# The end of a hyperbolic graph layer: lengths by algebra of row sums, one mixing pass, groups of three tiles into the next layer's sums, and masks turned by ScalarE

## The chip, the cores and the metric

The kernel runs on one core of a Trainium2 chip. TensorE multiplies matrices, VectorE and ScalarE do the elementwise work, GpSimd some of it, and the queues of SyncE and GpSimd start transfers. The metric is the device time of one execution, in microseconds. A profile is one execution, taken by the hardware profiler.

## The reference, cut to what matters

Four graph layers run behind one another on `x` (4096 rows of 128) with one adjacency `adj` (4096 x 4096, 0 or 1, about 0.8% ones). They are numbered 0 to 3. After each one its output is added to its input and the rows are normalised. Layer 2 is hyperbolic; `h` are the rows mapped to the ball:

```
a   = sigmoid(left[:, None] + right[None, :]) * adj         # attention, masked
pairwise logmap(h_i, h_j), weighted by a, summed over j     # u_i
h   = proj(expmap(u, h)); x_t = relu(logmap0(h)); out = proj(expmap0(x_t))
```

with `mobius_add(x, y) = ((1 + 2xy + y2) x + (1 - x2) y) / (1 + 2xy + x2 y2)`, `xy`, `x2`, `y2` being dot products of rows. Layer 3 works on the rows `z` that leave layer 2:

```
s   = exp(-(1/r - 1/mu)^2 / (2 sigma^2))   # one number here, r being the same wherever the mask is one
out = (mask @ (z @ W + B)) * s        # mask: one where adj is 0, with the diagonal cleared
```

## The kernel before, in words

The 4096 rows are 32 tiles of 128 rows (`NT`), and 8 chunks of 4 tiles (`NCH`, `KT`). The adjacency lies in SBUF for the whole run as one byte per pair, 0 or 64 (`adjT`, seen as bytes `adjU`); as an 8-bit float 64 is 2.0. Each engine has one program, written in one function, and runs it in order; semaphores, named in one list, join them. `link` on VectorE lets the next instruction wait for the one before; `tt`, `ts`, `stt` and `rec` are linked operations, mostly on `S(name)`, a 128x32 array with one value for each row. `act_do` asks ScalarE for a function and waits; `rsqrt` asks for `Ln` and `Exp` and refines the result with three operations.

**Factor stage of layer 2** (L1754 to L1771 on VectorE, L1118 to L1138 on ScalarE, L811 on TensorE): the factors of all pairs in 72 turns. `scores` (L1733) makes the row values of the attention on VectorE between the first pair of turns and the second.

**Attention loop** (128 turns, 16 for each chunk of destinations): ScalarE makes two sigmoids (L1166), VectorE multiplies them by the factors (`weigh`, L1812) and by the adjacency (`mask2`, L1820), TensorE adds them up over the sources (L858) and transposes some factors (L836). ScalarE copies the sums of a chunk out of PSUM during the next one (`copy2`); the sums of the last chunk stay there.

**End of layer 2** (L1827 to L1886): VectorE waits for the last matmuls, takes dot products of rows (L1283), scales the rows (L1264, ScalarE helps at L928), mixes them tile by tile (L1313), and does so twice, with row operations, square roots and tanh (L899) between; then it rectifies, measures lengths again, loads the layer's input `x` back from DRAM, adds (L1306), takes statistics (L1346) and normalises (L1374, with ScalarE, L931). `scale_weights3` prepares layer 3's weights on the way.

**Layer 3**: all 32 tiles are transposed (L600), copied by ScalarE in two halves (L940), and projected (L610). VectorE turns the adjacency of chunk 0 into a mask (`masks`, L1892, then four clears of the diagonal, L1895), splits the projected rows into two f16 parts (`split_h`, L1264, L1907), and TensorE sums chunk 0 (L873). VectorE then turns chunk 1, and in each later chunk `c` the mask of chunk `c + 2` ahead of the rows of chunk `c` (`rows3`). ScalarE copies one half of each chunk's sums (L1206).

Of the kernel before, what the change touches and what calls it, by code (L numbers as in the profile page):

```python
# [22 lines left out]
F16 = mybir.dt.float16  # L23
# [56 lines left out]
def gnn_stack(nc, x, adj, beta, W1, b1, W2, b2, W3, b3, hW, hb, att_wl, att_wr, att_b,  # L80
# [16 lines left out]
    with ctx:  # L97
# [40 lines left out]
        def S(name):  # L138

            name = {"rho": "c1", "half_ln": "c2", "z": "u", "ln_n": "xb", "mm": "sc_i", "ff": "sc_j", "atn": "b",  # L140
                    "alpha": "m", "beta": "yy", "rs": "rstd"}.get(name, name)
            if name not in used:
                used[name] = len(used)
                assert len(used) <= NS, name
            return scal[:, used[name], :]
# [87 lines left out]
        mrows = area(24 * KW, 14 * KW).rearrange("p (t f) -> p t f", f=D)  # L233
# [18 lines left out]
        def m_tile(t):  # L252

            k = t - (NT - KT)
            return mrows[:, t, :] if k < 0 else out2(NCH - 1)[:, k // 2, k % 2, 0:D]

        hs3 = area(0, 16 * KW, F16).rearrange("p (t s f) -> p t s f", s=2, f=D)
        W3s, B3s, hscale, absw, srow3 = (X2[:, k * P:(k + 1) * P] for k in range(5))
        st3 = X2[:, 9 * P:9 * P + 6 * NT].rearrange("p (t k) -> p t k", k=6)
        low3 = [X2[:, (12 + 4 * b) * P:(16 + 4 * b) * P].rearrange("p (k f) -> p k f", f=D) for b in range(2)]  # L260

        def sums3(c, part):
# [38 lines left out]
            "o2_copied", "m_read",  # L301
# [52 lines left out]
        BETA, NABS, ATTB, MU, SIG, S0, T0, T1, T2, NEGQ, BETAS = range(11)  # L354
# [11 lines left out]
        def _(sp):  # L366
# [156 lines left out]
            sp.wait_ge(s["m_read"], 1)  # L523
            sp.dma_start(W3s, W).then_inc(s["weights3_loaded"], 16)
            sp.dma_start(B3s, B.partition_broadcast(P)).then_inc(s["weights3_loaded"], 16)
            serve(lambda: sp.dma_start(T[:, :], x_d))
# [55 lines left out]
        def _(pe):  # L582
# [280 lines left out]
            ask_wait()  # L863
            nc.tensor.matmul(PS[:, 0, 0:P], ones[:, :], absw, start=True, stop=True).then_inc(s["pe_answered"], 1)
            ask_wait()
            to_columns(lambda t: A[:, t, :])
            project(W3s)
# [11 lines left out]
            for c in range(NCH):  # L879
                pe.wait_ge(s["mask_ready"], c + 1)  # L880
                if c >= 2:
                    pe.wait_ge(s["agg3_free"], c - 1)
                for J in range(NT):
                    if c == 0 and J % KT == 0:
                        pe.wait_ge(s["part_ready"], max(J // KT + 1, 2))
                    last = sum3(c, J)
                last.then_inc(s["agg3_ready"], 1)
# [3 lines left out]
        def _(act):  # L891
# [284 lines left out]

            nc.scalar.preload_act_table_set("sigmoid_and_others")
            for n in range(NCH * NP):
                sigmoids(n)
                if n % NP == 4 and n >= NP:  # L1180
                    copy2(n // NP - 1)

            scaled(A, Th, "g")
            trailing_squares("ss", A, range(NT))
            sqrt("ss")
            fn(S("y0"), S("y1"), ACT.Tanh)
            scaled(R, Th, "c1")
            trailing_squares("ss", R, range(NT - DQ))
            sqrt("ss")
            fn(S("y1"), S("y0"), ACT.Ln, bias=1.0)  # L1190
            fn(S("y2"), S("y0"), ACT.Ln, scale=-1.0, bias=1.0)
            squares("ss", R)
            sqrt("ss")
            fn(S("y0"), S("y1"), ACT.Tanh)
            sqrt("var")
            normalise()
            columns_copy()
# [28 lines left out]
        def _(dve):  # L1226
# [321 lines left out]
            def bias_point():  # L1548

                dve.wait_ge(s["weights2_loaded"], 16 * 7)  # L1550
                link(V.memset(par[:, NEGQ:NEGQ + 1], -0.25))
                for k, (c_, v) in enumerate(((T0, hbB), (T1, wlB), (T2, wrB))):
# [58 lines left out]
            def scale_weights3():  # L1611

                dve.wait_ge(s["weights3_loaded"], 32)
                stt(absw, W3s, -1.0, W3s, ALU.mult, ALU.max)
                pe_do()
                stt(absw, B3s, -1.0, B3s, ALU.mult, ALU.max)
                stt(hscale, PS[:, 0, 0:P], X_MAX, absw, ALU.mult, ALU.add)
                ts(hscale, hscale, 1.0 / HS, ALU.mult, TINY_BOUND, ALU.max)
                link(V.tensor_copy(srow3, hscale))
                rec(hscale, hscale)  # L1620
                tt(W3s, W3s, hscale, ALU.mult)
                tt(B3s, B3s, hscale, ALU.mult)

# [22 lines left out]
            tt(S("ss"), S("ss"), S("rstd"), ALU.mult)  # L1646
            ts(S("ss"), S("ss"), TINY_SQ, ALU.max)
# [85 lines left out]
            def scores():  # L1733
# [12 lines left out]
                dve.sem_inc(s["scores_ready"], 1)  # L1746

# [76 lines left out]
            for n in range(NCH * NP):  # L1824
                if n + 1 < NCH * NP:
                    weigh(n + 1)
                mask2(n)  # L1827
            dve.wait_ge(s["o2_copied"], NCH - 1)
            dve.wait_ge(s["c_used"], NCH * NP + NW)
            link(V.tensor_copy(S("u")[:, NT - KT:NT].rearrange("p (b k) -> p b k", k=2), out2(NCH - 1)[:, :, :, D]))  # L1830

            ts(S("ib"), S("b"), 0.5 / EDGE8, ALU.mult)
            dots("xy", tiles(Th), m_tile, scratch=R)
            tt(S("xy"), S("xy"), S("b"), ALU.mult)
            stt(S("g"), S("xy"), 2.0, S("u"), ALU.mult, ALU.subtract)
            tt(S("g"), S("g"), S("ib"), ALU.mult)
            scaled(A, Th, "g")
            by_tiles_squared(tiles(A), m_tile, "ib", tiles(A))
            dve.sem_inc(s["m_read"], 1)
            dots("xy", tiles(Th), tiles(A), scratch=R)  # L1840
            act_join()
            link(V.tensor_copy(S("at"), S("ss")))
            clip_norm(S("n"), "ss")
            ts(S("y2"), S("b"), EPS, ALU.max)
            rec(S("y2"), S("y2"))
            tt(S("y1"), S("y2"), S("n"), ALU.mult)
            act_do()
            rec(S("gb"), S("n"))
            tt(S("gb"), S("gb"), S("y0"), ALU.mult)
            tt(S("yy"), S("gb"), S("gb"), ALU.mult)  # L1850
            tt(S("yy"), S("yy"), S("at"), ALU.mult)
            tt(S("xy"), S("xy"), S("b"), ALU.mult)
            tt(S("xy"), S("xy"), S("gb"), ALU.mult)
            add_weights(S("x2"), S("xy"), S("yy"), S("c1"), S("c2"))
            tt(S("c2"), S("c2"), S("gb"), ALU.mult)
            tt(S("c1"), S("c1"), S("b"), ALU.mult)
            scaled(R, Th, "c1")
            dma_do(False)
            by_tiles_squared(tiles(R), tiles(A), "c2", tiles(R))
            dots("ss", tiles(R), tiles(R), first=NT - DQ)  # L1860
            act_join()
            clip_norm(S("n"), "ss")
            radius(S("f"), S("n"))
            tt(S("m"), S("n"), S("f"), ALU.mult)
            ts(S("m"), S("m"), EPS, ALU.max)
            artanh(S("at"), S("m"))
            rec(S("g"), S("m"))
            tt(S("g"), S("g"), S("at"), ALU.mult)
            tt(S("g"), S("g"), S("f"), ALU.mult)
            ts(R, R, 0.0, ALU.max)  # L1870
            squares("ss", R)
            tt(S("ss"), S("ss"), S("g"), ALU.mult)
            tt(S("ss"), S("ss"), S("g"), ALU.mult)
            clip_norm(S("n"), "ss")
            link(V.tensor_copy(S("y1"), S("n")))
            act_do()
            rec(S("y1"), S("n"))
            tt(S("g"), S("g"), S("y1"), ALU.mult)
            tt(S("g"), S("g"), S("y0"), ALU.mult)
            ts(S("n"), S("y0"), EPS, ALU.max)  # L1880
            radius(S("f"), S("n"))
            tt(S("g"), S("g"), S("f"), ALU.mult)
            scale_weights3()
            dve.wait_ge(s["dma_answered"], 16 * n_dma[0])
            by_tiles(tiles(R), tiles(R), "g", tiles(Trow))
            layer_norm()  # L1886


            def masks(c):

                m = adjU[:, :, bass.ds(c * CH, CH)]
                link(V.tensor_scalar(m, m, 0.5 * EDGE8, EDGE8, ALU.is_lt, ALU.mult))  # L1892
                for k in range(KT):
                    d = adjU[:, bass.ds(c * KT + k, 1), bass.ds(c * CH + k * P, P)]
                    ins = V.tensor_tensor(d, d, not_i[:, :].unsqueeze(1), ALU.mult)  # L1895
                ins.then_inc(s["mask_ready"], 1)

            pe_ask()
            masks(0)
            restf = X2[:, 5 * P:9 * P].rearrange("p (k f) -> p k f", f=P)  # L1900
            Bb = B3s.unsqueeze(1).to_broadcast([P, KT, D])

            def split_h(g):

                tt(restf, PSrow[:, g * KT:(g + 1) * KT, :], Bb, ALU.add)
                upper, lower = (hs3[:, g * KT:(g + 1) * KT, q, :] for q in range(2))
                link(V.tensor_copy(upper, restf))  # L1907
                tt(lower, restf, upper, ALU.subtract)
            for g in range(NCH):
                if g % (NCH // 2) == 0:  # L1910
                    dve.wait_ge(s["proj_ready"], 1 + g // (NCH // 2))
                split_h(g)
                dve.sem_inc(s["part_ready"], 1)


# [52 lines left out]
            masks(1)  # L1968
# [32 lines left out]
```

## Time and profile before

| | |
|---|---|
| Median of three runs | 1484.3 us (1482.56 to 1487.16) |
| The profiled execution | 1483.04 us |
| Its span, first to last instruction | 1481.3 us |
| Mean granted clock of TensorE | 0.921 |
| Busy share: TensorE, VectorE, ScalarE, GpSimd | 83%, 80%, 64%, 9% |

The span lies within the execution's own time; 1.7 us are outside it. Shares are means over stages with different limits. A granted clock of 1.00 is 2.4 GHz, 0.50 is 1.2 GHz.

### The profile page before, as it was taken

The page shows a single profiled execution, that of the slowest core. Times are in us where ns is not written, and L with a number is a line of the kernel's source. Part 1 is how long each engine was busy: PE and PEld are TensorE (multiplying, and loading weights), DVE is VectorE, ACT ScalarE, POOL GpSimd, SP SyncE. Part 2 cuts the span into 40 slices and gives each one's busy share as a digit, 9 for nine tenths or more (in the row PEclk, how much of TensorE's full clock was granted, in tenths as well). Part 3 has the DMA queues.
Part 4 walks back from the last instruction along what each step waited for, and adds up shares of the span by engine and source line. Part 5 has one row for each costly group of instructions (what it writes and reads, how often), then busy time and mean ns, then how long its engine had stood idle before and what let it go on. Part 6 is the DMA issues. An engine that isn't in the chain of part 4 may idle for free.

```text
span 1481.3 us, 23558 instructions
## 1 busy us (share of the span) xinstructions
PE 1231.0 (83%) x9247; PEld 916.9 (62%) x9247; DVE 1186.5 (80%) x1934; ACT 953.7 (64%) x1397; POOL 134.3 (9%) x93
## 2 busy tenths in 40 slices
PE   6999999999996899758887887499999994007997
PEld 5777777777775655532222222499999994006886
DVE  5777777787787123678899999799999998899994
ACT  6888888888886111257999999765665663531003
POOL 1000000000000000004445445000000000000000
PEclk9999999999998799969899999699999998558998
DMA  6555555555543000032433346776777671100002
GB/s 174 157 164 158 164 164 163 160 162 164 164 150 100 1 1 1 1 114 85 143 135 135 135 135 198 240 247 225 245 238 242 240 241 31 61 0 1 2 1 58
DMA packets 150508, 192.62 MB, mean 130 GB/s; under 512 B 9525, under 2 KB 121054, under 8 KB 149982
## 3 DMA queue, kind: packets, MB, share of 16 engines
q1 hardware_dynamic: 150206, 190.58, 40.0%
q8 instruction: 73, 1.20, 0.3%
q0 software_dynamic: 192, 0.54, 0.1%
q14 instruction: 37, 0.30, 0.1%
HBM read 147.02 MB, written 44.07 MB: 129 GB/s over the span
## 4 chain that ended last, share of the span: by engine, by line
PE 49%; DVE 25%; ACT 18%; issue 6%; DMA 2%; DVEq 0%; SPq 0%; ACTq 0%
PE PS L686 14%; PE PS L659 10%; PE PS L873 7%; PE PS L710 6%; DVE arena L1820 5%; PE PS L858 5%; DVE arena L1812 4%; ACT arena L1132 4%; ACT arena L1118 4%; ACT PS L1138 4%; ACT PS L1126 2%; PE PS L643 2%; PE PS L728 2%; DVE scal L1264 1%; DVE arena L1445 1%
## 5 line engine op out<-in xcount | busy, mean ns | idle before, releaser
L686 PE MATMUL PS<-A,arena 128*128 128x129 f32 x2048 | 260.5, 280 | 4.6 <-DVE arena L1445 4.6
L858 PE MATMUL PS<-T,arena 128*128 128x129 f32 x2048 | 243.9, 277 | 16.8 <-DVE arena L1820 16.8
L858 PEld LDWEIGHTS PS<-T,arena 128*128 128x128 f32 x2048 | 236.5, 193 | 19.1 <-issue 17.5
L1166 ACT ACTIVATE arena<-arena,scal 128x512 f32<-128x512 f32 x256 | 170.7, 715 | 114.7 <-DVE arena L1812 113.8
L686 PEld LDWEIGHTS PS<-A,arena 128*128 128x128 f32 x2048 | 239.1, 192 | 6.9 <-DVE arena L1445 5.8
L1445 DVE TENSOR_TENSOR arena<-arena,adjT 128x1024 f32<-128x1024 f32 x128 | 156.7, 1224 | 83.3 <-ACT arena L1010 82.9
L811 PE MATMUL PS<-T 128*128 128x512 f32 (+1 forms) x288 | 167.9, 667 | 47.9 <-DVE arena L1754 46.8
L659 PE MATMUL PS<-T 128*128 128x512 f16 x768 | 187.8, 381 | 0.0
L1435 DVE SCALAR_TENSOR_TENSOR arena<-arena,PS 128x1024 f32<-128x1024 f32 x128 | 156.2, 1220 | 20.5 <-PE PS L659 6.5
L1003 ACT ACTIVATE arena<-arena,scal 128x512 f32<-128x512 f32 x256 | 169.2, 710 | 0.7 <-DMA arena<-row_scalar 0.7
L1010 ACT ACTIVATE arena<-arena,par 128x1024 f32<-128x1024 f32 x128 | 159.0, 1242 | 0.3 <-DVE arena L1435 0.3
L1820 DVE TENSOR_TENSOR arena<-arena,adjT 128x1024 f32<-128x1024 f32 x128 | 155.4, 1215 | 0.0
L578 POOL TENSOR_TENSOR arena<-arena 128x1024 f32<-128x1024 f32 x72 | 128.9, 1798 | 177.1 <-DVE arena L1771 120.8
L873 PE MATMUL PS<-arena,adjT 128*128 128x256 f16 x1024 | 113.8, 275 | 11.3 <-DVE adjT L1895 10.7
L1017 ACT CAST adjT<-PS 128x512 uint16<-128x512 f32 x128 | 74.9, 585 | 64.3 <-PE PS L643 64.3
L873 PEld LDWEIGHTS PS<-arena,adjT 128*128 128x128 fp8e4 x1024 | 100.9, 99 | 24.1 <-DVE adjT L1895 11.0
L659 PEld LDWEIGHTS PS<-T 128*128 128x128 f16 x768 | 75.2, 98 | 62.8 <-issue 1.1
L811 PEld LDWEIGHTS PS<-T 128*128 128x128 f32 x288 | 45.3, 198 | 84.2 <-DVE arena L1754 63.3
L710 PE MATMUL PS<-adjT,arena 128*64 128x512 fp8e4 x768 | 90.2, 390 | 4.1 <-DVEq L1580 4.1
L1762 DVE SCALAR_TENSOR_TENSOR PS<-PS,arena 128x1024 f32<-128x1024 f32 x72 | 80.9, 1168 | 15.7 <-ACT PS L1126 15.7
L1754 DVE TENSOR_SCALAR arena<-PS 128x1024 f32<-128x1024 f32 x72 | 83.1, 1155 | 9.2 <-PE PS L812 9.1
L1771 DVE SCALAR_TENSOR_TENSOR arena<-PS,arena 128x1024 f32<-128x1024 f32 x72 | 80.6, 1159 | 12.2 <-ACT PS L1138 10.8
(188 smaller groups left out, 1473.0 us busy)
## 6 DMA issues: line engine op xcount, KB each, us to landing
arena<-in_adj_dram SPq DMA_DIRECT2D x128, 512.0 KB, 3.7
A<-factor SPq DMA_DIRECT2D x128, 512.0 KB, 4.6
factor<-arena SPq DMA_DIRECT2D x136, 256.0 KB, 2.6
arena<-row_scalar SPq DMA_DIRECT2D x14, 256.0 KB, 4.0
A<-in_x_dram SPq DMA_DIRECT2D x4, 512.0 KB, 6.1
x_spill<-A SPq DMA_DIRECT2D x1, 2048.0 KB, 7.2
h_spill<-arena SPq DMA_DIRECT2D x4, 512.0 KB, 4.4
T<-h_spill SPq DMA_DIRECT2D x4, 512.0 KB, 5.1
```

What stands on the lines that cost most here:

```text
L659: last = nc.tensor.matmul(PS[:, 2 * (n % 2) + jj, :], a[:, J * P:(J + 1) * P], b[:, c * CH:(c + 1) * CH], start=(k == 0), stop=(k == 2))
L686: last = nc.tensor.matmul(out_group(c, k), ring[n % NR][:, at:at + P], X1[:, J, :], start=(J == 0 and k in (0, KT - 1)), stop=(J == NT - 1 ...
L710: last = nc.tensor.matmul(PS[side:side + HW, half, :], hs[:, J, :], adjT[:, J, c * CH:(c + 1) * CH], start=(J < 2), stop=(J >= NT - 2))
L811: nc.tensor.matmul(o, T[:, J * P:(J + 1) * P], T[:, start:start + width], start=True, stop=False)
L858: last = nc.tensor.matmul(out2(c)[:, k // 2, k % 2, :], wbuf[n % NW][:, at:at + P], Trow1[:, J, :], start=(J == 0 and k % 2 == 0), stop=(J ...
L873: last = nc.tensor.matmul(PS[:, 2 * (c % 2) + k // 2, (k % 2) * 2 * D:(k % 2 + 1) * 2 * D], adjT[:, J, at:at + P], hs3[:, J, :, :].rearran ...
L1003: ins = nc.scalar.activation(ring[n % NR][:, jj * CH:(jj + 1) * CH], lnn_b[c % 2], ACT.Tanh, scale=0.5, bias=S("half_ln")[:, J:J + 1])
L1010: nc.scalar.activation(ring[n % NR], ring[n % NR], ACT.Exp, scale=par[:, BETAS:BETAS + 1], bias=par[:, NABS:NABS + 1]).then_inc(s["exp_rea ...
L1166: nc.scalar.activation(sig[n % NSIG][:, jj * CH:(jj + 1) * CH], srow[c % 2], ACT.Sigmoid, bias=S("sc_j")[:, J:J + 1]).then_inc(s["sig_read ...
L1435: V.scalar_tensor_tensor(out=ring[n % NR], in0=ring[n % NR], scalar=1.0, in1=PS[:, 2 * (n % 2):2 * (n % 2) + 2, :].rearrange("p b f -> p ( ...
L1445: V.tensor_tensor(e, e, adjU[:, 2 * jp:2 * jp + 2, c * CH:(c + 1) * CH], ALU.mult)\
L1820: V.tensor_tensor(w, w, adjU[:, 2 * jp:2 * jp + 2, c * CH:(c + 1) * CH], ALU.mult)\
```

## The change

1. *Fourteen row operations more in `scores`*, which prepare factors for the end of the layer, and one constant in `bias_point`.
2. *ScalarE turns masks.* In the attention loop, from turn 17 to 79, behind every second turn's sigmoids, one instruction of 128x1024 bytes turns a sixteenth of the adjacency of chunk 0, then chunk 1 (64 minus the value), once that chunk's products are done. VectorE only clears the diagonals later.
3. *The end of layer 2 anew.* VectorE starts on the seven chunks of sums that lie in SBUF. Each row of sums is split into a part along `h` and a rest (`h_dots`, `along`, `perp_rows`); ScalarE squares the rests. Lengths of everything that follows are worked out from those row values, so one pass (`mix_rows`) makes the mixed rows up to a factor. ScalarE rectifies them and sums them and their squares; VectorE takes the dot products with `x`, which is loaded straight into `A` behind the loop. Mean and variance of the added rows follow from those sums. The square roots are `Ln` and `Exp`; ScalarE loads tables ahead of each tanh and after it. Layer 3's weights are loaded within the loop.
4. *Groups of three tiles.* For each of eleven groups, ScalarE and VectorE scale `x`, VectorE adds the mixed rows, TensorE transposes, ScalarE copies, TensorE projects (the bias is a matmul of its own with one row), ScalarE writes the upper f16 part, VectorE the lower, and TensorE adds the group into chunk 0's sums. Chunk 1's sums follow at once.

The diff, cut to its core:

```diff
@@ scores
                 dve.sem_inc(s["scores_ready"], 1)
+                link(V.tensor_copy(S("hx"), S("y0")))
+                tt(S("hh"), S("x2"), S("ib"), ALU.mult)
...
+                tt(S("k1"), S("k1"), S("hx"), ALU.add)
@@ ScalarE, attention loop and behind it
+            def turn_off(c, jp):
+                m = adjU[:, 2 * jp:2 * jp + 2, c * CH:(c + 1) * CH]
+                nc.scalar.activation(m, m, ACT.Identity, scale=-1.0, bias=par[:, EDGE_C:EDGE_C + 1])\
+                    .then_inc(s["turned_off"], 1)
...
+                k = (n - NP) // 2
+                if n >= NP and n % 2 == 1 and k < CHUNKS_BY_ACT * NP:
+                    if k % NP == 0:
+                        act.wait_ge(s["c_ready"], (k // NP + 1) * NP)
+                    turn_off(k // NP, k % NP)
+            nc.scalar.preload_act_table_set("natural_log_exp_and_others")
+            copy2(NCH - 1)
+            for t in range(NMSQ):
+                if t % KT == 0:
+                    act.wait_ge(s["perp_rows"], t // KT + 1)
+                m_square(t)
+            rsqrt("ss")
+            nc.scalar.preload_act_table_set("exp_and_others")
             fn(S("y0"), S("y1"), ACT.Tanh)
+            nc.scalar.preload_act_table_set("natural_log_exp_and_others")
...
@@ VectorE, behind the attention loop
             dve.wait_ge(s["o2_copied"], NCH - 1)
-            dve.wait_ge(s["c_used"], NCH * NP + NW)
-            dots("xy", tiles(Th), m_tile, scratch=R)
-            scaled(A, Th, "g")
-            by_tiles_squared(tiles(A), m_tile, "ib", tiles(A))
-            dots("xy", tiles(Th), tiles(A), scratch=R)
...
-            by_tiles(tiles(R), tiles(R), "g", tiles(Trow))
-            layer_norm()
+            h_dots(0)
+            for g in range(1, NCH - 1):
+                if g == 4:
+                    dve.wait_ge(s["c_used"], NCH * NP - 2 + NW)
+                h_dots(g)
+                along((g - 1) * KT, g * KT)
+                perp_rows(g - 1)
...
+            rsqrt(S("rs"), "ss", [lambda: mix_rows(2), lambda: mix_rows(3)])
...
+            rsqrt(S("rs"), "ss", [lambda: first_masks(0)])
...
+            rsqrt(S("rstd"), "ss", [lambda: first_masks(1)])
...
+            def y_scale(g):
+                t = group(g)[0]
+                V.tensor_scalar(A[:, t, :], A[:, t, :], col("rstd", t), col("shift", t), ALU.mult, ALU.add)\
+                    .then_inc(s["scaled_dve"], 1)
+            def y_rows(g):
+                dve.wait_ge(s["scaled_dve"], g + 1)
+                dve.wait_ge(s["scaled_act"], g + 1)
+                for t in group(g):
+                    ins = V.scalar_tensor_tensor(out=A[:, t, :], in0=mrows[:, t, :], scalar=col("n", t),
+                                                 in1=A[:, t, :], op0=ALU.mult, op1=ALU.add)
+                ins.then_inc(s["norm_ready"], 1)
...
-            masks(1)
             for c in range(NCH):
                 if c + 2 < NCH:
                     masks(c + 2)
@@ TensorE, layer 3
-            to_columns(lambda t: A[:, t, :])
-            project(W3s)
+            def y_project(g):
+                pe.wait_ge(s["ycol_copied"], g + 1)
+                if g == 0:
+                    pe.wait_ge(s["w3_ready"], 1)
+                if g >= 3:
+                    pe.wait_ge(s["part_ready"], g - 2)
+                for i, t in enumerate(group(g)):
+                    o = y_projected(g)[:, i * P:(i + 1) * P]
+                    nc.tensor.matmul(o, tile_T(t), W3s, start=True, stop=False)
+                    last = nc.tensor.matmul(o, ones[0:1, :], B3s[0:1, :], start=False, stop=True)
+                last.then_inc(s["rows3_projected"], 1)
...
+            for i in range(NG + 6):
+                if i < NG:
+                    y_columns(i)
+                if 0 <= i - 2 < NG:
+                    y_project(i - 2)
+                if 0 <= i - 6:
+                    first_sums(i - 6)
+            for c in range(1, NCH):
                 pe.wait_ge(s["mask_ready"], c + 1)
@@ SyncE, behind the attention loop
-            sp.wait_ge(s["m_read"], 1)
+            sp.wait_ge(s["sig_ready"], (NCH - 1) * NT)
             sp.dma_start(W3s, W).then_inc(s["weights3_loaded"], 16)
...
-            serve(lambda: sp.dma_start(T[:, :], x_d))
+            sp.wait_ge(s["tile_weighed"], NCH * NP + NSIG)
+            sp.wait_ge(s["tf_ready"], lower_before(NCH * NP))
+            sp.dma_start(A[:, :, :].rearrange("p t f -> p (t f)"), x_d).then_inc(s["x_back"], 16)
```

## Rows read from the trace of the kernel before

**Rows 1.** Busy us and records of each engine by stage; granted clock, share of DMA engines, GB/s.

```profile
860.00:920.00 60.00, 47.11 (x98) 13.22 (x98) 54.39 (x50) 59.49 (x49) 29.34 (x16) 0.94 0.54 171
...
952.70:1236.80 284.10, 283.21 (x2513) 280.77 (x2514) 282.61 (x249) 166.76 (x259) 0.00 (x0) 1.00 0.69 234
1236.80:1332.70 95.90, 3.57 (x27) 3.09 (x26) 82.96 (x413) 43.53 (x191) 0.00 (x0) 0.54 0.06 24
1332.70:1371.20 38.50, 27.18 (x224) 25.25 (x225) 35.25 (x45) 5.90 (x6) 0.00 (x0) 0.85 0.00 1
1371.20:1470.90 99.70, 99.63 (x896) 88.43 (x896) 82.32 (x105) 16.12 (x38) 0.00 (x0) 0.98 0.07 20
1470.90:1481.30 10.40, 0.00 (x0) 0.00 (x0) 5.72 (x22) 1.64 (x4) 0.00 (x0) 0.63 0.08 25
```

**Rows 2.** Order of time, start and length in us: loop's end, start of chunk 1.

```profile
1234.47 2.35 DVE L1820 TENSOR_TENSOR arena<-arena,adjT 128x1024 f32<-128x1024 f32 x2
...
1239.69 0.16 DVE L1830 COPY scal<-PS 128x4 f32<-128x4 f32 x1 [2.87 <-PE PS L858]
...
1371.20 4.00 PE L873 MATMUL PS<-arena,adjT 128*128 128x256 f16 x20 [10.67 <-DVE adjT L1895]
```

**Rows 3.** Order of time, ScalarE in the attention loop, one line per turn.

```profile
1218.71 1.33 ACT L1166 ACTIVATE arena<-arena,scal 128x512 f32<-128x512 f32 x2 [0.93 <-DVE arena L1812]
...
1220.97 1.33 ACT L1166 ACTIVATE arena<-arena,scal 128x512 f32<-128x512 f32 x2 [0.93 <-DVE arena L1812]
```

**Rows 4.** Costliest groups of the page: busy us, mean ns; idle before.

```profile
L1010 ACT ACTIVATE arena<-arena,par 128x1024 f32<-128x1024 f32 x128 | 159.0, 1242 | 0.3 <-DVE arena L1435 0.3
```

**Rows 5.** Order of time around the scores in the factor stage.

```profile
691.21 2.35 DVE L1771 SCALAR_TENSOR_TENSOR arena<-PS,arena 128x1024 f32<-128x1024 f32 x2 [0.25 <-DVE scal L1267]
...
692.52 1.73 ACT L1126 ACTIVATE PS<-arena 128x1024 f32<-128x1024 f32 x2 [1.41 <-DVE arena L1771]
```

**Rows 6.** VectorE's groups by form, 1236.8 to 1371.1: busy us, mean ns.

```profile
L1892 DVE TENSOR_SCALAR adjT<-adjT 128x16384 uint8<-128x16384 uint8 x3 | 26.1, 8690 | 0.2 <-DVE A L1374 0.2
L1313 DVE SCALAR_TENSOR_TENSOR arena<-A,scal,arena 128x128 f32<-128x128 f32 x32 | 8.5, 346 | 0.9 <-ACT arena L928 0.9
...
L1283 DVE CUSTOM_DVE_ANT_0 arena<-T,A 128x128 f32<-128x128 f32 x32 | 6.9, 285 | 0.2 <-DVE A L1313 0.2
L1346 DVE BATCH_NORM_STATS2 arena<-arena 128x6 f32<-128x128 f32 x32 | 6.3, 276 | 0.0
...
L1273 DVE RECIPROCAL scal<-scal 128x32 f32<-128x32 f32 x12 | 4.2, 353 | 3.3 <-ACT scal L899 3.0
```

**Rows 7.** Order of time: small row operations, one behind another.

```profile
1270.38 1.32 DVE L1264 TENSOR_TENSOR scal<-scal 128x32 f32<-128x32 f32 x6
```

**Rows 8.** ScalarE's groups by form, 1236.8 to 1371.1.

```profile
L899 ACT ACT_TABLE_LOAD x8 | 10.3, 1283 | 0.1
L923 ACT ACTIVATE arena<-A 128x128 f32<-128x128 f32 x32 | 9.4, 296 | 2.3 <-DVE A L1313 2.3
...
L931 ACT ACTIVATE A<-arena,scal 128x128 f32<-128x128 f32 x12 | 4.7, 479 | 1.8 <-DVEq L1372 1.8
```

**Rows 9.** ScalarE's groups by form at layer 2's start, 623 to 638.

```profile
L1066 ACT COPY arena<-PS 128x384 f32<-128x384 f32 x10 | 5.1, 515 | 0.0
```

**Rows 10.** TensorE's groups by form, 1236.8 to 1371.1.

```profile
L873 PE MATMUL PS<-arena,adjT 128*128 128x256 f16 x128 | 14.1, 273 | 0.6 <-DVEq L1913 0.6
L610 PE MATMUL PS<-arena,T 128*128 128x128 f32 x64 | 7.4, 276 | 0.0
L600 PE MATMUL PS<-ident,A 128*128 128x128 f32 x32 | 5.8, 367 | 26.8 <-DVEq L1247 26.8
```

**Rows 11.** TensorE by stretch: length, busy us, records, granted clock, DMA share, GB/s.

```profile
628.00:630.00 2.00, 2.00 (x20) 1.00 0.00 0
1336.00:1337.00 1.00, 1.00 (x6) 0.50 0.00 0
1337.00:1338.00 1.00, 1.00 (x11) 0.97 0.00 0
```

## What the change should do to the time

> **What bounds the kernel now.** I read the busy time by stage first [rows 1]. In the factor stage ScalarE is the full engine (59.5 of 60 us). In layer 2's attention loop TensorE and VectorE are both full (283.2 and 282.6 of 284.1 us) and ScalarE is not (166.8). The end of layer 2, 1236.8 to 1332.7, belongs to VectorE (83.0 of 95.9 us) with TensorE nearly still. Layer 3 is TensorE's again (99.6 of 99.7), and 10.4 us of last sums and stores follow. The order of time gives the three edges I need [rows 2]: VectorE's last loop product ends at 1236.82 (1234.47 + 2.35), but its next work waits 2.87 us for the last matmuls; and chunk 1 of layer 3 starts at 1371.20, after TensorE stood still 10.67 us for the mask of that chunk. So of the 134 us from 1236.8 to 1371.2 VectorE sets almost all, and everything behind 1371.2 only follows. The sum below asks when chunk 1's sums can start, and what the stages before lose for it.
>
> **Before the end stage: two small losses.** *ScalarE turns the masks of chunks 0 and 1.* That is 32 new instructions of 128x1024 bytes, one behind every second turn from turn 17 to 79. ScalarE works two turns of 1.33 us in each two periods of 2.26 us and idles 0.93 per turn for VectorE [rows 3], so 1.86 us per pair is free. No row has bytes in and out on ScalarE; the nearest of this size is the f32 one, 1.24 us [rows 4]. I take that: it fits, and costs nothing in the steady state. From below it could not gain (VectorE and TensorE are full); from above, 1.86 us is where it starts to cost. The first one waits for VectorE's sixteenth mask product, and ScalarE's next sigmoids queue behind it. VectorE does two products per 2.26 us period, 1.13 each; the sixteenth mask product is three of them behind the product that frees ScalarE, and the product that needs the next sigmoids is five behind: 3.4 us of wait plus 1.24 and 1.33 of work against 5.7, so 0.3 us once.
>
> *Fourteen more row operations in `scores`.* They stand between the first factor products and the third, and there ScalarE already waits 1.41 us for VectorE's product [rows 5]. One small operation behind another takes 0.22 us (six in 1.32) and a reciprocal 0.17 more [rows 6, 7]: 11 x 0.22 + 3 x 0.39 = 3.6 us. ScalarE, full from there on [rows 1], cannot win it back. Bounds: 0 if a buffered turn hid it, 3.6 if all lands. I take 3.6, since the wait named in the row is already open. The one extra constant in `bias_point` is below 0.1 us.
>
> **The end stage, on VectorE from 1236.82.** The wait for the last matmuls goes: the first seven chunks of sums already lie in SBUF, and the last is copied by ScalarE while VectorE works on the others. The passes that leave VectorE's path are the two scalings ahead of a mix, the rectification of all rows, the statistics of 20 of 32 tiles, and the third mix and the normalisation, which move into the groups. What remains, at 0.216 us for a dot product of a tile, 0.266 for a tile pass, 0.197 for statistics of a tile [rows 6]:
> 1. Up to the perpendicular rows: 34 dots 7.3, 32 tile passes 8.5, eight small operations 1.8, nine hand-overs of some 0.1 (the longest one shown is 0.25 [rows 5]) 0.9: 18.5, to 1255.3. ScalarE's 30 squares at 0.294 [rows 8] run behind each group and end 0.7 us after the last one, covered by two dots and eight row operations.
> 2. To the mixing factor: 37 small operations 8.1, two reciprocals 0.3, four on 128x128 1.2: 9.6, to 1264.9. The tanh needs two table loads of 1.28 us [rows 8]; the first starts when the root is done, 4 us before VectorE wants the tanh, so it is hidden; were it not, 1.3.
> 3. Mix, lengths, rectified sums: 32 tile passes 8.5, 25 small operations with one reciprocal 5.7, 32 dots 6.9, 12 statistics 2.4, seven on twelve columns 1.5, the weight columns' copy and reciprocal 1.2 (an estimate: four times as wide as the reciprocal of 0.35 in [rows 6], less its fixed part), two more small 0.4, hand-overs 0.3: 26.9, to 1291.8. ScalarE has some 22 us of rectifying and squaring (48 tiles at 0.294, three whole groups) and ends about 6 us before VectorE asks for it. That margin is its cover.
> 4. To the row factors: 18 small operations 4.0, the weights' scaling 0.6, eight diagonal clears (the same four per chunk as before, each under a tile pass) 1.8: 6.4, to 1298.2.
>
> **The three-tile groups.** The first transposes can start when ScalarE has scaled two tiles (0.39 each [rows 8]) and VectorE has mixed three: 1299.9. Per full group VectorE then needs 0.27 + 0.80 for its tile passes and some 0.5 for a subtraction of the size that ScalarE copies in 0.52 [rows 9], 1.6 us; ScalarE 0.79 + two such copies = 1.8. TensorE has 3 transposes, 12 projection passes (each matmul of f32 is two records, and the bias row is a matmul of its own) and 12 sums: 160 records at 0.116 and 128 at 0.110 [rows 10] over the whole, 18.5 + 14.1 = 32.6 us, 3.1 per group. So TensorE sets the pace here. The bias matmuls have one row of weights and no row to compare with; they cost nothing at best (7.4 us less) and as much as the projection's at worst. I take the worst, being the same shape in columns. The clock: TensorE has been still and starts at 0.50 (its level of 1.2 GHz, against 1.00 for 2.4). Before, 32 transposes in that state took 5.8 us [rows 10] against 32 x 0.116 = 3.7; I take the same 2.1 us of loss, and 1.5 us for seventeen group hand-overs. The first sums end at 1299.9 + 32.6 + 2.1 + 1.5 = 1336.1, and chunk 1's mask has long been ready, both masks being cleared at step 4.
>
> What speaks for the clock: with nothing but transposes behind it TensorE's granted clock was 0.50 in 1336 to 1337 and 0.97 in the next microsecond; in the groups of three at the start of layer 2, which are paced by ScalarE, it was 1.00 from 628 on [rows 11]. The Trainium skill (TensorE: Matmul & The Clock Gate, Part 4: PE-mode transpose) says that the full clock does not engage for transposes, since they do not count as busy in the same way. By that rule a phase that starts with transposes would stay at half speed, which is the first rival below. The trace does not agree with it: the rise from 0.50 to 0.97 came with transposes alone.
>
> **Layer 3.** Seven chunks took 99.7 us [rows 1]. Chunk 1 began cold, 20 matmuls in 4.00 us [rows 2] where 0.110 each would make 2.2; that 1.8 goes, as TensorE comes to it running. VectorE is free some 4 us before 1336, so chunk 2's mask (8.7 us [rows 6] and four clears) is ready near 1342, and needed at 1350: hidden with about 8 us to spare. 1336.1 + 97.9 + 10.4 = 1444.4. With the 3.6 and 0.3 from before: 1448.3 against 1481.3, 33.0 us less. The profiled execution took 1483.04 in all, 1.7 more than its span, so 1450.0; the median of the runs is 1.3 above it: **1451 us**.
>
> **The rivals.**
> *The groups run at half clock.* If the mix of short bursts and hand-overs never lifts the clock, 32.6 us become 65.2; the first sums end near 1367, the cold start of chunk 1 stays, and the span is 1367 + 99.7 + 10.4 + 3.9 = 1481, no change. For it: TensorE waits on two engines per group. Against it: [rows 11], and 3.1 us of work per group against 1.8. Half of it, a rise halfway, gives 1467.
> *ScalarE becomes the loop's bound (the one that ends slower).* Above 1.86 us per turned mask pair, each of the 32 pairs is late by the rest. At 2.9 us it costs 33 us and eats the gain; at 3.5 us the time is 1503. For it: bytes are a form that ScalarE shows nowhere here. Against it: [rows 4], and two thirds of the free time is enough at that price.
> *The score operations are hidden:* 1447.5. Only if ScalarE's wait in [rows 5] closes by itself.
> *A given-back gain.* If the new rows arrive but VectorE is still late for chunk 2 (for which its tail would have to end 8 us later than counted), TensorE stands still again as in [rows 2]; with 10 us, 1461.
> *It does not do what it says:* ScalarE's chain of squares and rectified sums, not VectorE, ends last in steps 1 to 4. For it: ScalarE does some 31 us of work there. Against: 6 us of margin. At 1.5 times the price it would add some 8 us: 1459.
>
> **How the numbers follow.** Forecast as worked out 0.72; scores hidden 0.08; half clock in whole 0.04, in part 0.05; ScalarE bound in the loop 0.06, half of that past 2.9 us; chunk 2 late 0.03; ScalarE's chain 0.02. The forecast's own range is 1445 to 1458 (7.4 us down for the bias rows, some 7 up for hand-overs and the clock). To hold eight in ten it reaches down to 1442, with hidden scores and cheap bias rows together, and up to 1462. A change of this kernel counts from about 0.3%, 4.5 us. Faster by more: 0.92, all cases but these: within it, the whole half clock, 0.04; slower, the dear byte turns and what I have not thought of, 0.04.
>
> **What would show it.** In the changed profile: VectorE's first dot product right behind the last mask product, near 1237 plus the 3.9 us of shift; ScalarE's turned masks at 1.0 to 1.3 us, and the loop still 284 us long; ScalarE's wait after the first products near 5 us instead of 1.41; the row factors ready 61 us after the loop; eleven groups in some 36 us with TensorE full from the third on, at 1.00; no gap of TensorE before chunk 1. Wrong would be: ScalarE full in the loop, a granted clock of 0.50 past the first groups, VectorE waiting for ScalarE within steps 1 to 4, or TensorE waiting on a mask again.

## Result and the profile after

The changed kernel took **1474.2 us** (median of 7 runs, 1471.0 to 1478.6) against 1484.5 us for the kernel before: a ratio of 0.993, 95% interval 0.991 to 0.995. The forecast was 1451, range 1442 to 1462. A gain came, but 10 us of it and not 33. The profiled execution took 1473.3 with a span of 1471.6, against the 1448.3 that the sum gave.

First the stretches of the changed kernel (as [rows 1]: length, then busy us and records of TensorE, its weight loads, VectorE, ScalarE, GpSimd, then the granted clock, DMA share, GB/s).

```profile
952.70:1236.80 284.10, 282.79 (x2502) 280.09 (x2501) 282.10 (x250) 199.28 (x293) 0.00 (x0) 1.00 0.70 236
...
1304.00:1340.00 36.00, 35.86 (x122) 25.85 (x120) 12.36 (x39) 11.54 (x29) 0.00 (x0) 0.50 0.00 1
1340.00:1341.00 1.00, 1.00 (x5) 0.72 (x4) 0.00 (x0) 0.23 (x1) 0.00 (x0) 0.65 0.00 0
1341.00:1357.00 16.00, 16.00 (x105) 12.37 (x104) 2.23 (x4) 2.76 (x6) 0.00 (x0) 1.00 0.00 1
1357.00:1363.00 6.00, 6.00 (x56) 5.36 (x56) 4.53 (x12) 0.78 (x3) 0.00 (x0) 1.00 0.01 3
1363.00:1461.00 98.00, 98.00 (x899) 87.69 (x897) 80.03 (x105) 16.67 (x38) 0.00 (x0) 1.00 0.07 20
```

The line from 1304 to 1340 is the whole surprise. TensorE counts as busy for 35.86 of 36 us, the clock stays at 0.50, and 122 records pass where the same time at [rows 10]'s prices would hold some 310. Now the edges in order of time: the stages before that line, and its beginning.

```profile
693.75 1.73 ACT L1176 ACTIVATE PS<-arena 128x1024 f32<-128x1024 f32 x2 [4.91 <-DVE arena L1902]
...
945.90 1.23 DVE L1943 TENSOR_TENSOR arena<-arena,A 128x1024 f32<-128x1024 f32 x1 [0.87 <-ACT arena L1216]
...
1236.40 2.35 DVE L1951 TENSOR_TENSOR arena<-arena,adjT 128x1024 f32<-128x1024 f32 x2
...
1302.52 3.00 PE L888 MATMUL PS<-ident,A 128*128 128x128 f32 x9 [41.27 <-DVE A L2178]
1305.31 0.64 PE L900 MATMUL PS<-arena,T 128*128 128x128 f32 x2
1305.87 0.79 PE L901 MATMUL PS<-arena,ones 1*128 1x128 f32 x2
1306.60 0.80 PE L900 MATMUL PS<-arena,T 128*128 128x128 f32 x2
1307.32 0.79 PE L901 MATMUL PS<-arena,ones 1*128 1x128 f32 x2
```

From the end of the loop (1238.75) to the first transposes (1302.52) it is 63.8 us; steps 1 to 4 and the first group's wait gave 63.1. Then comes the price. Two records of the projection (L900) and two of the bias (L901, one row of 128) start 0.72 to 0.73 us apart: 0.36 per record, where the sum had 0.116. The row's length (0.80) is no price, since neighbours overlap; the distance of the starts is. Later, at full clock:

```profile
1348.75 0.49 PE L900 MATMUL PS<-arena,T 128*128 128x128 f32 x2
1349.17 0.48 PE L901 MATMUL PS<-arena,ones 1*128 1x128 f32 x2
1349.58 0.49 PE L900 MATMUL PS<-arena,T 128*128 128x128 f32 x2
```

A tile costs 0.83 us here (1348.75 to 1349.58): 0.21 per record, still not 0.116. So two things are wrong with the group phase, the clock and the price per record at either clock. The weight loads by form, in 1300 to 1340, show what the busy share hides: an idle time ahead of the loads of the projection and of the bias (the last figure of each line), ended by nothing that the profile names ("issue"). In the run with full rows, below, it is 0.0 for both.

```profile
L900 PEld LDWEIGHTS PS<-arena,T 128*128 128x128 f32 x38 | 9.9, 319 | 2.7 <-issue 2.7
L901 PEld LDWEIGHTS PS<-arena,ones 1*128 1x128 f32 x36 | 9.0, 308 | 4.0 <-issue 4.0
```

### The profile page after: what moved, and what is told of

Read it like the earlier page. It is cut to its first block, busy times and chain, and to the rows that moved or that the text cites. A ratio compares the mean times of both kernels' runs of the same rounds, so it can differ in the third digit from the quotient of the medians.

```text
span 1471.6 us, 23693 instructions
## 1 busy us (share of the span) xinstructions
PE 1266.8 (86%) x9311; PEld 939.4 (64%) x9311; DVE 1149.0 (78%) x1879; ACT 986.1 (67%) x1440; POOL 134.4 (9%) x93
## 4 chain that ended last, share of the span: by engine, by line
PE 47%; DVE 25%; ACT 19%; issue 7%; DMA 1%; SPq 0%; DVEq 0%; ACTq 0%
PE PS L702 15%; PE PS L675 10%; PE PS L908 8%; DVE arena L1951 7%; PE PS L726 6%; DVE arena L1943 5%; ACT arena L1182 4%; ACT arena L1168 4%; ACT PS L1188 4%; ACT arena L1216 3%; ACT PS L1176 2%; PE PS L659 2%; DVE scal L1393 2%; PE PS L744 2%; DVE arena L1574 1%
```

## Experiments

Theory 1: the one-row bias matmuls do both, they hold the clock down and make the records dearer. Theory 2: a phase of short passes that starts cold stays at half clock whatever its rows. Theory 3: one row holds the clock, but the price comes from two weights taking turns. All edits are to the changed kernel.

**Full rows in the bias matmul**

```
-  nc.tensor.matmul(o, ones[0:1, :], B3s[0:1, :], start=False, stop=True)
+  nc.tensor.matmul(o, ones[:, :], B3s, start=False, stop=True)      # B3s scaled by 1/P besides
```

> The bias matmul of each tile uses all 128 rows of the ones and of the bias (which lies in all 128 rows already), and the bias is scaled by 1/128 besides; same columns, same count. Theory 1 (the one-row bias matmuls keep TensorE's clock at 0.50, and make a record of the projection cost 0.36 us there and 0.21 at 1.00 instead of 0.116): the clock is 1.00 from the third group on, a record costs near 0.12, first sums end near 1340 instead of 1363, span near 1449. Theory 2 (a phase of short passes that starts cold stays at 0.50 whatever its rows): clock 0.50 until about 1340 as before, span 1468 to 1475. Theory 3 (one-row rows hold the clock, but the price of 0.21 comes from alternating two weights): clock 1.00 early, record 0.2, span near 1460.

Measured: 1448.5 us, ratio 0.974 (0.971 to 0.977), span 1448.9. In order of time and by stretch:

```profile
1312.21 0.39 PE L900 MATMUL PS<-arena,T 128*128 128x128 f32 x2
1312.44 0.39 PE L901 MATMUL PS<-arena,ones 128*128 128x128 f32 x2
1312.66 0.49 PE L888 MATMUL PS<-ident,A 128*128 128x128 f32 x3
```
```profile
1309.00:1310.00 1.00, 1.00 (x7) 1.00 (x6) 0.99 (x5) 0.96 (x3) 0.00 (x0) 0.50 0.06 16
1310.00:1311.00 1.00, 1.00 (x10) 1.00 (x10) 0.57 (x3) 0.00 (x0) 0.00 (x0) 0.84 0.00 0
1311.00:1330.00 19.00, 19.00 (x174) 18.39 (x173) 10.43 (x30) 11.71 (x28) 0.00 (x0) 1.00 0.01 1
```

The clock rises as the first group ends and is 1.00 from the second on, and a pair of records starts every 0.22 us, 0.11 each, with the same count, columns and weights taking turns. Theories 2 and 3 fall with this run: two weights in turn cost nothing if both have 128 rows.

**No bias at all**

```
-  nc.tensor.matmul(o, tile_T(t), W3s, start=True, stop=False)
-  last = nc.tensor.matmul(o, ones[0:1, :], B3s[0:1, :], start=False, stop=True)
+  last = nc.tensor.matmul(o, tile_T(t), W3s, start=True, stop=True)
```

> Leaves out the bias of layer 3's projection: one matmul per tile instead of two. Theory 1: clock 1.00 from the third group on, records at 0.116, TensorE's work in the groups 25 us, first sums end near 1333 to 1336, span near 1444. Theory 2: clock 0.50 for most of the groups, record 0.22, work 50 us less what the clock gives back, span near 1460. Theory 3: as theory 1.

Measured: 1440.9 us, clock 1.00 from 1307 on, a group's six projection records 0.67 us. Against full rows 7.6 us less; 64 records of 0.111 are 7.1. The span, 1438.5, is 5.5 below what theory 1 gave.

**Full-row matmuls ahead of the groups**

```
+  pe.wait_ge(s["w3_ready"], 1)
+  for _ in range(13):
+      nc.tensor.matmul(PS[:, 1, 0:P], ones[:, :], ident[:, :], start=True, stop=True)
```

> Thirteen matmuls with full rows (ones by identity, f32, into a bank that is written afresh later) are put ahead of the first transposes, from 1296.7 on, while TensorE stands still; the one-row bias matmuls stay. Theory 1: the clock may be 1.00 at 1302 but falls back to 0.50 within the first groups; span 1468 to 1473. Theory 2: the clock is 1.00 from 1302 on and stays; at 0.21 per record the groups' work is some 45 us instead of 61, span near 1457.

Measured: 1470.2 us. By stretch:

```profile
1300.00:1302.00 2.00, 2.00 (x12) 2.00 (x11) 1.72 (x10) 0.71 (x2) 0.00 (x0) 0.50 0.00 0
1302.00:1304.00 2.00, 1.45 (x10) 1.02 (x9) 1.89 (x8) 1.91 (x6) 0.00 (x0) 0.95 0.00 0
...
1310.00:1312.00 2.00, 2.00 (x13) 1.49 (x12) 0.94 (x4) 1.04 (x3) 0.00 (x0) 1.00 0.00 0
1312.00:1313.00 1.00, 1.00 (x5) 0.76 (x4) 0.97 (x5) 0.58 (x2) 0.00 (x0) 0.72 0.00 0
...
1316.00:1340.00 24.00, 24.00 (x84) 17.20 (x85) 5.71 (x17) 5.45 (x13) 0.00 (x0) 0.50 0.00 1
```

The clock was won (1.00 from 1303) and lost again at 1312, with the groups running and TensorE not idle from 1305.3 on. The last run below ("both") has such matmuls ahead too, waits no shorter between its first transposes, and a bias on full rows, and there the clock stays at 1.00 to 1340. So it is the groups' own content that takes it, as theory 1 says.

**One bias matmul per group, full rows**

```
   for i, t in enumerate(group(g)):
       nc.tensor.matmul(y_projected(g)[:, i*P:(i+1)*P], tile_T(t), W3s, start=(i == 0), stop=False, ...)
+  last = nc.tensor.matmul(y_projected(g) by tiles, ones[:, :], B3s.unsqueeze(1).to_broadcast([P, n, D]),
+                          start=False, stop=True, ...)
```

> One bias matmul per group instead of three, of 384 columns and all 128 rows, behind the three projections; weights change 4 times per group instead of 6. Theory 1: as the run with full rows, clock 1.00 early, span near 1449, or 1 us less. Theory 2: clock 0.50 until about 1340, span 1465 to 1475. Theory 3: clock early, records nearer 0.12 than with full rows and three bias matmuls, so some 5 to 8 us less than that run.

Measured: 1448.8 us, the same as three matmuls. The number of weight changes between full-row matmuls is not worth anything here, as theory 1 had it.

**One bias matmul per group, one row**

The same edit with `ones[0:1, :]` and `B3s[0:1]` (and the bias not divided).

> One bias matmul per group of 384 columns, with one row as in the change; the three projections of a group stand side by side. If it is the change between 128 and one row that costs (each change once instead of three times per group), the records of the projection are back near 0.12 but for the one next to the bias: 11 groups save some 8 x 0.09 us each, 8 us in all at full clock, and span is near 1460 if the clock still stays at 0.50 for long, near 1450 if it rises in the first groups. If one row holds the clock whatever its share, the granted clock is 0.50 past 1330.

Measured: 1454.5 us, span 1452.0, some 4 us more than expected for a clock that rises in the first groups. The clock in the first of them, and a group at full clock:

```profile
1310.00:1316.00 6.00, 6.00 (x34) 3.90 (x33) 4.06 (x13) 3.94 (x10) 0.00 (x0) 0.97 0.02 4
```
```profile
1313.59 0.83 PE L900 MATMUL PS<-arena,T 128*128 128x128 f32 x6
1314.36 0.91 PE L902 MATMUL PS<-arena,ones 1*128 1x384 f32 x2
1315.19 0.55 PE L888 MATMUL PS<-ident,A 128*128 128x128 f32 x3
```

The projection's six records take 0.77 us instead of the 0.67 of the run without bias, the bias 0.83 where the full-row one of 384 columns took 0.64 (1315.04 to 1315.68 in that run). So one visit to one-row weights and back costs some 0.3 us, paid once per group instead of three times. The clock was 0.97 over 1310 to 1316 and 1.00 after: a single row in the group does not hold it down whatever its share. A group has as many one-row columns here as in the changed kernel (768, in two records instead of six). What differs is that they stand together, behind six projection records on full rows, and that the rows change a third as often.

**Half the rows**

`ones[0:64, :]`, `B3s[0:64, :]`, scaled by 1/64, three per group.

> As the run with full rows, but the bias matmuls use 64 of 128 rows (bias scaled by 1/64). If any row count other than 128 costs the change of shape: 0.2 us per record at 1.00 and 0.36 at 0.50 as with one row; with the clock 1.00 early, span near 1460. If half the rows count half for the clock it may stay at 0.50: 1470. If only a single row does all this: as with full rows, near 1449.

Measured: 1470.9 us, as with one row: lines of 0.79 us that start 0.72 apart, and a clock of 0.50 until 1335.

```profile
1307.09 0.79 PE L901 MATMUL PS<-arena,ones 64*128 64x128 f32 x2
1307.81 0.79 PE L900 MATMUL PS<-arena,T 128*128 128x128 f32 x2
```
```profile
1328.00:1334.00 6.00, 6.00 (x25) 4.40 (x24) 1.69 (x5) 1.64 (x4) 0.00 (x0) 0.50 0.00 0
```

It is not the single row; 64 rows are as bad in both respects.

**One-row matmuls ahead of the groups** and **half-row matmuls ahead of the groups**

Both on the full-row kernel: the thirteen matmuls of the third experiment, with `ones[0:1, :], B3s[0:1, :]` and with `ones[0:64, :], B3s[0:64, :]`. Here nothing of 128 rows stands between them, so no change of rows. (The third experiment multiplied the ones by the identity, these two multiply them by the bias.)

> The run with full rows, and thirteen matmuls of one row each, one behind the other, ahead of the first transposes (the bias row by ones into a bank written afresh later), so that one-row work stands without a change of row count between. Theory 1a (few rows hold the clock down): the clock stays at 0.50 through these 26 records and rises only some 4 us into the groups, near 1309 to 1310. Theory 1b (the stall at each change of row count holds it down, not the rows): the records stand 0.22 us apart, the clock rises to 1.00 about 4 us after the first of them, before the first transposes.

> As the run with thirteen one-row matmuls ahead of the groups (26 records), but with 64 rows each; the bias matmuls in the groups have full rows. That one-row records left the clock at 0.50 leaves open why 64 rows did too in the groups. If half the rows already count too little: the clock stays at 0.50 through the 26 records, as with one row, and rises only in the groups. If the stalls at the changes of row count did it there: the clock rises to 1.00 during the 26 records, as with full rows. The span is near 1447 either way, 1 to 2 us less in the second case.

Measured: 1448.2 and 1445.8 us, one run each. First one row (order of time, and stretches), then 64 rows:

```profile
1298.14 5.91 PE L926 MATMUL PS<-arena,ones 1*128 1x128 f32 x26 [35.57 <-DVE arena L2023]
1303.98 2.84 PE L888 MATMUL PS<-ident,A 128*128 128x128 f32 x9
```
```profile
1302.00:1304.00 2.00, 2.00 (x11) 1.77 (x10) 1.85 (x8) 2.00 (x6) 0.00 (x0) 0.50 0.00 0
...
1306.00:1307.00 1.00, 1.00 (x5) 1.00 (x6) 0.85 (x4) 1.00 (x4) 0.00 (x0) 0.50 0.00 0
1307.00:1308.00 1.00, 1.00 (x8) 1.00 (x7) 0.99 (x5) 0.67 (x2) 0.00 (x0) 0.57 0.00 0
```
```profile
1295.75 5.92 PE L926 MATMUL PS<-arena,ones 64*128 64x128 f32 x26 [35.54 <-DVE arena L2023]
```
```profile
1300.00:1302.00 2.00, 2.00 (x10) 1.78 (x10) 1.89 (x8) 1.93 (x6) 0.00 (x0) 0.50 0.00 0
1302.00:1304.00 2.00, 1.86 (x8) 1.08 (x7) 1.83 (x8) 1.46 (x4) 0.00 (x0) 0.50 0.00 0
```

In both, 26 records stood 0.22 us apart without a gap, the price of full rows at half clock, and the clock did not move. It rose behind nine transposes and six records of the first group, just as in the run with full rows and nothing ahead, so the part-row records had counted for nothing. The 26 records with 128 rows were followed by 1.00 before the first transposes. So work on part of the rows can leave the clock down without any stall, and a change between part and full rows costs time at full clock too. Variant 1b of the theory (the stalls hold the clock, not the rows) falls for these records. In the groups the two are not separated: with as many one-row columns and a third of the changes (the run with one bias matmul of one row) the clock rose and stayed, so the number of changes, or the order that goes with it, has a part there. No run shows which.

**The bias as one f16 matmul per group**

```
+  B3s scaled by 2/P; bias16 = f16 of B3s, and in rows 64 to 127 the f16 of what is left; ones16 = 1
+  last = nc.tensor.matmul(y_projected(g) by tiles, ones16, bias16.unsqueeze(1).to_broadcast([P, n, D]),
+                          start=False, stop=True, ...)
```

> The bias as one f16 matmul per group, 384 columns, 128 rows: the upper f16 part of the bias in rows 0 to 63, the rest in rows 64 to 127, both scaled by 1/64. It should replace 64 f32 records of 0.111 us (7.1 us) by 11 records of some 0.17 (1.9 us), and cost VectorE 0.6 us before the groups: span near 1444, clock 1.00 early. If switching between f32 and f16 weights costs as the one-row switches did, 2 to 4 us more.

> The f16 bias run once more, as the base of the next two on this chip: 1444 to 1446.

Measured: 1444.6 us, and 1445.6 in the second set. One f16 record of 384 columns takes 0.16 us at full clock; switching between f32 and f16 weights costs nothing that shows.

**The masks of chunks 0 and 1 back on VectorE** (on the full-row kernel)

```
-  CHUNKS_BY_ACT = 2
+  CHUNKS_BY_ACT = 0
-  dve.wait_ge(s["turned_off"], (c + 1) * NP)
+  link(V.tensor_scalar(m, m, 0.5 * EDGE8, EDGE8, ALU.is_lt, ALU.mult))
```

> The run with full rows, but the masks of chunks 0 and 1 are turned by VectorE, each where the change clears its diagonal, and not by ScalarE in the attention loop. If ScalarE's turns are free in the loop: 2 x 8.7 us more, span near 1466, and the loop of the same length within 1 us. If they cost the loop anything, that much less: the loop would be shorter by it.

Measured: 1465.5 us, 17.0 more than full rows, for two passes of 8.7 us [rows 6]. (The two ran on different chips; set each against the kernel before on its own chip, it is 18.7.) From the loop's first product on VectorE to the end of its last it is 294.5 us, and 292.3 in the full-row run. That is 2.2 us apart, where 1 us was allowed for, but the thirteen profiled executions with ScalarE's turns spread from 292.1 to 295.1, and the kernel before has 292.4: no cost of the turns shows in the loop.

**The fourteen score operations spread out** and **both**

```
-  (fourteen operations behind scores_ready)
+  if p in (2, 4, 6, 8):
+      constants(p // 2 - 1)          # three or four of them
```

> The f16 bias run, with the fourteen row operations behind the scores split into four pieces of three or four, each behind a later pair of factor products (pairs 2, 4, 6 and 8), where VectorE has some 1 us of idle time per pair. If the wait of 4.9 us that ScalarE has after the first products is a loss that nothing makes good: ScalarE waits 1.4 us there again and the time is 3 to 3.5 us less. If the loss was covered, or the pieces cost as much where they now stand: within 1 us of the base.

> The run with spread operations, and twelve matmuls of full rows ahead of the first transposes, so that the groups begin at full clock. The groups lose some 2 us while the clock is 0.50 (9 transposes and 6 projection records at 0.22 instead of 0.11); 1.5 to 2 us less than the spread run if nothing else paces the first groups, the same if VectorE's rows do.

Measured on one chip: base 1445.6 (1445.4 to 1447.5), spread 1442.4 (1441.4 to 1445.4), spread with full-row matmuls ahead 1441.5 us (ratio 0.971, 0.969 to 0.973). The wait that was 4.91 us is back to its old size, and 3.2 us came off:

```profile
691.15 1.73 ACT L1180 ACTIVATE PS<-arena 128x1024 f32<-128x1024 f32 x2 [1.42 <-DVE arena L1913]
```

Starting the groups at full clock brought 0.9 us more, which lies within the intervals of the two runs; whether it is worth anything stays open.

## Why the prediction was wrong, step by step

**The step that failed** is "The three-tile groups", and in it this sentence: "The bias matmuls have one row of weights and no row to compare with; they cost nothing at best (7.4 us less) and as much as the projection's at worst." Neither the bound nor the missing row was right. The groups, from the first transpose to the last of chunk 0's sums, took 60.7 us (1302.5 to 1363.2, that is 1357.02 plus 56 sums at 0.11) where the sum had 36.2. With full rows they took 34.2 (1306.3 to 1340.5, 1334.32 plus the same 56). Of the 26.5 us between the two runs 12.3 are the price of going between one row and 128 at full clock (32 tiles x (0.83 - 0.445)). The other 14.2 are left for the clock: a group without sums started every 4.87 us at 0.50 (1309.49 to 1314.36) and every 2.78 at 1.00 in the run with matmuls ahead. The first two lines are from the changed kernel, the last two from that run:

```profile
1309.49 0.90 PE L888 MATMUL PS<-ident,A 128*128 128x128 f32 x3
1314.36 0.90 PE L888 MATMUL PS<-ident,A 128*128 128x128 f32 x3
```
```profile
1308.08 0.55 PE L888 MATMUL PS<-ident,A 128*128 128x128 f32 x3
1310.86 0.55 PE L888 MATMUL PS<-ident,A 128*128 128x128 f32 x3
```

So two terms of the step were mis-sized: the bias at its "worst", and the 2.1 us for the clock, taken from 32 transposes, where half clock lasted to 1340. A bias of one row is not bounded by its own records; it makes its neighbours dearer, and the bound has to hold for the pair.

There was a row to compare with. The factor stage multiplies 128 rows and then 16 rows into one sum, in order of time in the kernel before, at clock 1.00:

```profile
729.34 0.70 PE L811 MATMUL PS<-T 128*128 128x256 f32 x2 [0.98 <-DVE arena L1754]
729.97 0.28 PE L812 MATMUL PS<-A 16*128 16x256 bf16 x1
730.18 0.70 PE L811 MATMUL PS<-T 128*128 128x256 f32 x2
```

Two f32 records of 256 columns take 0.63 us (729.34 to 729.97); at [rows 10]'s rate, 128 columns in 0.116, they are 0.46. The 16-row record takes 0.21, and a sum's record of 256 columns 0.110. So a visit to 16 rows costs 0.17 + 0.10 = 0.27 us beyond its work. (The type changes too, from f32 to bf16; going from f32 to f16 and back cost nothing that shows in the f16 run.) For 32 tiles that is 8.6 us at full clock, and the sum would have been 1459.6 instead of 1451. It is short of the 12.3 found, but it is the sign that was missed: the row says nothing of the clock, which is 1.00 there.

**The clock.** The prediction argued from [rows 11] that transposes alone raise it, and so they did in the kernel before. In the run without bias it rose behind nine transposes and six projection records, all on 128 rows. The prediction did not ask whether all of the work in the groups was of that kind. The rival "the groups run at half clock" had the right event and the wrong ground: it named the waits on two engines, but TensorE waited for nobody (35.86 of 36.00 us busy). It had 0.09 in all, with 1467 and 1481; 1474 lies between, since the clock rose in the microsecond from 1340 (0.65), once the sums of 128 rows had joined the groups. The Trainium skill (TensorE: Matmul & The Clock Gate, Why this matters for your kernels) advises to keep TensorE busy without a break to get past half clock. By that the groups would have had it; the trace does not agree, with 35.86 of 36.00 us busy at 0.50, as the busy share counts matmuls on one row too.

**What held.**
- Steps 1 to 4 with the first group's wait: 63.8 us against 63.1. VectorE waited 0.2 us in all from the loop's end to the first transposes, and for itself, so ScalarE's chain was not last in them.
- The loop: ScalarE turned its masks at 1.13 us each, and TensorE and VectorE stayed full. The wait that the turns added was 2.1 us on ScalarE, where the sum had 0.3, and no cost of it shows in the loop's length. Here are the turned masks, from ScalarE's groups in 950 to 1239, where [rows 4] had lent 1.24:

```profile
L1237 ACT ACTIVATE adjT<-adjT,par 128x1024 uint8<-128x1024 uint8 x32 | 36.3, 1134 | 2.1 <-DVE arena L1951 2.1
```

- The scores: the wait went from 1.41 to 4.91 us, 3.5 where 3.6 were counted, and 3.2 came back in medians when they were spread. The rival "hidden" falls. In the one profiled execution the loop began only 1.4 us later than before, because what lies ahead of the scores ran faster by chance: the end of that wait lies between 692.6 and 699.0 in the profiled executions that share the code up to there. A single span is no judge of 3 us.
- Layer 3: 97.9 us from the last sum of chunk 0 (1363.2) to 1461.1, as counted, with TensorE full; no mask was late. The tail is 10.5 against 10.4.
- With the bias on full rows the span is 1448.9 against 1448.3. That it is this close is partly luck: in that execution the loop ended 1.8 us later than in the sum (1242.5 against 1236.8 + 3.9), the first transposes came another 0.7 later, and the groups were 2.0 us shorter (34.2 against 36.2).

## What to carry to other kernels

A matmul on few rows is not cheap because it is small: beside full-row matmuls it cost a stall each way here, and it left TensorE's clock at half, alone as well as in every tile's turn; fill the rows (repeat the row and divide by the count), or gather such matmuls into one. A full busy share does not say that TensorE works at its rate: divide the stretch by its records, read the distance between starts, and look at the granted clock beside it. Before an operation is called one that the trace does not show, search the whole trace for its shape, the other stages too.

## What the runs showed of the hardware that was not expected

- Going from 128 rows to 1 or 64 and back cost 0.385 us for each tile's projection and bias at full clock (0.83 against 0.445), and 0.6 at half clock (1.45 against the 0.85 of full rows); 64 rows cost the same as one.
- 26 records of one row or of 64 rows, 0.22 us apart, left the granted clock at 0.50; 26 of 128 rows were followed by 1.00. In the groups with one bias row per tile the clock fell from 1.00 to 0.50 while TensorE counted as busy throughout; with the same one-row columns in one matmul per group it stayed at 1.00.
- ScalarE maps 128x1024 bytes onto bytes in 1.13 us, a little less than f32 of the same count (1.24 in [rows 4]).
